# Linear attention stage: rests on GpSimd, transposes back a step later, query copy ahead of the key exponential

### Which function is being tuned?

```python
def _L0_xattn_ref(x, context, Wq, Wkv, Wout, b_out, g):      # x is layernormed by the caller
    scale = DIM_HEAD ** (-0.5)
    q = jnp.einsum('oc,bcn->bon', Wq, x)
    kv = jnp.einsum('oc,bcn->bon', Wkv, context)
    k, v = jnp.split(kv, 2, axis=1)
    q = jax.nn.softmax(split_heads(q), axis=-2) * scale
    k = jax.nn.softmax(split_heads(k), axis=-1)
    v = split_heads(v)
    ctx = jnp.einsum('bhdn,bhen->bhde', k, v)
    out = jnp.einsum('bhde,bhdn->bhen', ctx, q)
    out = jnp.einsum('oc,bcn->bon', Wout, out.reshape(b, h * e, n)) + b_out[None, :, None]
    mean = jnp.mean(out, axis=1, keepdims=True)
    var = jnp.var(out, axis=1, keepdims=True)
    return (out - mean) * jax.lax.rsqrt(var + 1e-05) * g
```

### What does the change do?

VectorE's two subtractions for the context and two for the normed x go to GpSimd, each to another step; GpSimd waits for its own latest query multiplication ahead of them. The norm runs a step earlier on GpSimd, the normed x a step earlier on VectorE and its rounding a step earlier on ScalarE. The variance and the scaling come at the head of step 6. The transposes back of tile t - 1 move from step 7 to step 0 of the next span, behind the key context, and the addition to x from step 0 to step 1. ScalarE copies the transposed queries out ahead of the key exponential. TensorE waits for the split input of one sequence at a time, at steps 0 and 4, where it waited for both at step 0; a new semaphore lead protects the normed x, a single buffer.

```diff
@@ -1745,27 +1745,50 @@
                 pool.wait_ge(s["rstd2"], t + 1)
                 nc.gpsimd.tensor_tensor(dev[:, :, :], dev[:, :, :], per_channel(crstd), ALU.mult).then_inc(s["z"], 1)
 
+            def context_rest(t, u, b):
+                pool.wait_ge(s["cs_hi"], t * 2 + b + 1)
+                nc.gpsimd.tensor_tensor(cs[other(b), u, b, :], cx[own(b), u, :], cs[own(b), u, b, :].bitcast(F32),
+                                        ALU.subtract).then_inc(s["cs_lo"], 1)
+                pool.wait_ge(s["cs_lo"], t * 2 + b + 1)
+
+            def normed_rest(t, u, b):
+                pool.wait_ge(s["xs_hi"], t * 2 + b + 1)
+                nc.gpsimd.tensor_tensor(xs[other(b), u, b, :], xln[own(b), :], xs[own(b), u, b, :].bitcast(F32),
+                                        ALU.subtract).then_inc(s["xs_lo"], 1)
+                pool.wait_ge(s["xs_lo"], at("xs_lo", t * 2 + b + 1))
+
             def step(t, u, j, ahead, new, mid, old, older):
+                if j == 6 and old:
+                    scaled(t - 1)
                 if j == 0 and mid:
                     queries(t, u, UN - 1)
                 if j and new:
                     queries(t + 1, 1 - u, j - 1)
-                if j == 3 and ahead:
+                if j == 2 and ahead:
                     norm(t + 2, u)
+                if j in (3, 4, 5, 7) and ahead:
+                    pool.wait_ge(s["q"], (t + 1) * UN + j)
+                if j in (3, 4) and ahead:
+                    context_rest(t + 2, u, j - 3)
+                if j in (5, 7) and ahead:
+                    normed_rest(t + 2, u, (j - 5) // 2)
                 if j == 4 and old:
                     squares(t - 1)
-                if j == 6 and old:
-                    scaled(t - 1)
 
             for b in range(2):
                 nc.gpsimd.memset(kc[other(b), b, :], 0.0).then_inc(s["kz"], 1)
             pool.wait_ge(s["kz"], 2)
+            for b in range(2):
+                context_rest(0, 0, b)
             norm(0, 0)
+            pool.wait_ge(s["rstd"], 1)
+            for b in range(2):
+                normed_rest(0, 0, b)
...
             def normed(t, u):
                 dve.wait_ge(s["rstd"], t + 1)
+                dve.wait_ge(s["xs_lo"], at("xs_lo", t * 2))
                 nc.vector.tensor_scalar(xln[:, :], c.X[:, t, :], mv[:, u, 0:1], rstd[:, u:u + 1],
                                         ALU.subtract, ALU.mult).then_inc(s["xln"], 1)
-
-            def normed_rest(t, u):
-                for b in range(2):
-                    dve.wait_ge(s["xs_hi"], t * 2 + b + 1)
-                    nc.vector.tensor_tensor(xs[other(b), u, b, :], xln[own(b), :], xs[own(b), u, b, :].bitcast(F32),
-                                            ALU.subtract).then_inc(s["xs_lo"], 1)
-
-            def context_rest(t, u):
-                for b in range(2):
-                    dve.wait_ge(s["cs_hi"], t * 2 + b + 1)
-                    nc.vector.tensor_tensor(cs[other(b), u, b, :], cx[own(b), u, :], cs[own(b), u, b, :].bitcast(F32),
-                                            ALU.subtract).then_inc(s["cs_lo"], 1)
...
             def step(t, u, j, ahead, new, mid, old, older):
-                if j == 0 and older:
+                if j == 1 and older:
                     add(t - 2)
+                if j == 6 and old:
+                    variance(t - 1)
                 if new:
                     key_max(t + 1, 1 - u, j)
...
                 if j == 3 and ahead:
-                    context_rest(t + 2, u)
-                if j == 4 and ahead:
                     normed(t + 2, u)
-                if j == 6 and ahead:
-                    normed_rest(t + 2, u)
-                if j == 6 and old:
-                    variance(t - 1)
...
                 if j and new:
                     query_exp(t + 1, 1 - u, j - 1)
+                if mid:
+                    queries_out(t, j)
                 if new:
                     key_exp(t + 1, 1 - u, j)
-                if mid:
-                    queries_out(t, j)
                 if j == 2 and ahead:
                     context_rounded(t + 2, u)
-                if j == 5 and ahead:
+                if j == 4 and ahead:
                     normed_rounded(t + 2, u)
...
             def key_logits(t, u, j):
 
-                if j == 0:
-                    pe.wait_ge(s["cs_lo"], t * 2 + 2)
+                if j % KC == 0:
+                    pe.wait_ge(s["cs_lo"], t * 2 + j // KC + 1)
...
             def query_logits(t, u, j):
 
+                if j % KC == 0:
+                    pe.wait_ge(s["xs_lo"], at("xs_lo", t * 2 + j // KC + 1))
                 if j == 0:
-                    pe.wait_ge(s["xs_lo"], t * 2 + 2)
                     pe.wait_ge(s["qsub"], at("qsub", t * UN - 1))
...
             def back(t):
 
                 pe.wait_ge(s["z"], t + 1)
-                pe.wait_ge(s["mtev"], at("mtev", t * 4 + 4))
...
-                if j == 7 and old:
-                    if mid:
-                        pe.wait_ge(s["mtev"], at("mtev", t * 4 + 2))
-                    back(t - 1)
+                if j == 0 and older:
+                    pe.wait_ge(s["mtev"], at("mtev", t * 4 - 2))
+                    back(t - 2)
...
             spans(pe, step)
+            pe.wait_ge(s["mtev"], at("mtev", LAST * 4 + 4))
+            back(LAST)
```

More of the change, by code:

```diff
@@ L1655, in stage_linear @@
         block = ctx.enter_context(nc.Block())
-        LEAD = {"kexp": 1, "qsub": 3, "ktev": 1, "qdev": 1, "tk": 16, "kcev": 1, "mtev": 1, "dev": 1}
+        LEAD = {"kexp": 1, "qsub": 3, "ktev": 1, "qdev": 1, "tk": 16, "kcev": 1, "mtev": 1, "dev": 1, "xs_lo": 1}
         def at(name, count):
@@ L1767, in _ @@
         def _(dve):
-            for x in ("qsub", "mtev", "dev"):
+            for x in ("qsub", "mtev", "dev", "xs_lo"):
                 dve.sem_inc(s[x], LEAD[x])
@@ L1893, in _ @@
             centred_weights()
-            context_rest(0, 0)
             dve.wait_ge(s["x0"], 16)
@@ L1897, in _ @@
             normed(0, 0)
-            normed_rest(0, 0)
             spans(dve, step, loaded=True)
```

### What did one profiled run look like?

The page is one execution under the profiler, slowest core; times in us unless marked ns, Lnnn a source line. Parts: engine busy times, 40 slices in busy tenths (PEclk is TensorE's granted clock), DMA queues, the critical chain, the costliest instruction groups (busy, mean ns, idle before and its releaser), DMA issues. The chain is left out here.

```text
span 3661.6 us, 52046 instructions
## 1 busy us (share of the span) xinstructions
PE 3331.0 (91%) x17696; PEld 2740.6 (75%) x17696; DVE 1992.6 (54%) x3287; ACT 1226.7 (34%) x2630; POOL 1048.6 (29%) x795
## 2 busy tenths in 40 slices
PE   5999778888877889999999999978999999999977
PEld 4888656666665658888888888756788888888744
DVE  6434388888846654444554444555544444444543
ACT  2222156666532223333333333312333333333311
POOL 1223233343420223233333323223412222132120
PEclk8999979999988889999999999988999999999967
DMA  4333410000001111111111111000111111111001
GB/s 140 99 102 94 123 47 13 17 11 17 9 10 48 58 31 45 49 37 46 37 32 49 37 49 37 12 9 26 53 49 37 52 54 37 49 37 55 15 15 46
DMA packets 169706, 163.17 MB, mean 45 GB/s; under 512 B 11600, under 2 KB 143312, under 8 KB 163104
## 3 DMA queue, kind: packets, MB, share of 16 engines
q1 hardware_dynamic: 169632, 162.23, 14.4%
HBM read 123.40 MB, written 38.80 MB: 44 GB/s over the span
## 5 line engine op out<-in xcount | busy, mean ns | idle before, releaser
L864 DVE TENSOR_TENSOR X<-X,at_ps_wo 128x512 f32<-128x512 f32 x256 | 175.9, 687 | 730.4 <-PE at_ps_wo L720 730.4
L720 PE MATMUL at_ps_wo<-at_wo_hi,at_ot_hi 128*128 128x512 f32 x1024 | 427.8, 418 | 19.3 <-DVE at_ot_lo L852 19.3
L609 POOL TENSOR_TENSOR at_prob<-at_prob,at_rc 128x1024 f32<-128x1024 f32 x64 | 121.8, 1903 | 1082.3 <-DVE at_rc L896 1082.3
L664 PE MATMUL at_ps_q<-at_xt_hi,at_wq_hi 128*128 128x512 f32 x1024 | 427.6, 418 | 2.8 <-DVE at_xt_lo L841 2.8
L664 PE MATMUL at_ps_q<-at_xt_lo,at_wq_hi 128*128 128x512 f32 x1024 | 405.9, 396 | 0.0
L664 PE MATMUL at_ps_q<-at_xt_hi,at_wq_lo 128*128 128x512 f32 x1024 | 405.2, 396 | 0.0
L785 ACT CAST at_ot_hi<-at_ps_pv 128x512 fp32r<-128x512 f32 x256 | 150.1, 586 | 761.1 <-PE at_ps_pv L707 760.7
L720 PE MATMUL at_ps_wo<-at_wo_hi,at_ot_lo 128*128 128x512 f32 x1024 | 400.8, 391 | 0.0
L720 PE MATMUL at_ps_wo<-at_wo_lo,at_ot_hi 128*128 128x512 f32 x1024 | 399.9, 391 | 0.0
L684 PE MATMUL at_ps_sc<-at_k,at_q 128*128 128x64 f32 x2048 | 349.5, 276 | 0.0
L684 PEld LDWEIGHTS at_ps_sc<-at_k,at_q 128*128 128x128 f32 x2048 | 302.3, 191 | 18.4 <-ACT at_q L773 0.5
(11 more groups left out here) (284 smaller groups left out, 7037.1 us busy)
## 6 DMA issues: line engine op xcount, KB each, us to landing
at_v_raw<-v_scratch SPq DMA_DIRECT2D x256, 128.0 KB, 3.0
v_scratch<-kv_vsb SPq DMA_DIRECT2D x32, 512.0 KB, 3.6
kT_scratch<-kv_kts SPq DMA_DIRECT2D x32, 512.0 KB, 4.1
at_wq_raw<-wq_dram SPq DMA_DIRECT2D x16, 1024.0 KB, 5.1
at_k<-kT_scratch SPq DMA_DIRECT2D x64, 256.0 KB, 2.7
at_wo_raw<-wo_dram SPq DMA_DIRECT2D x16, 1024.0 KB, 5.3
kv_kts<-wkv_dram SPq DMA_DIRECT2D x4, 1024.0 KB, 5.7
kv_ct<-ctxT_dram SPq DMA_DIRECT2D x16, 256.0 KB, 4.4
```

Of the source, the lines that this page charges most:

```text
L609: nc.gpsimd.tensor_tensor(half, half, over_keys(rc[:, :]), ALU.mult).then_inc(s["prob"], 1)
L664: mm = nc.tensor.matmul(q_ps[h % 2][:, :, :], w[:, r, h, :], x[:, r, 512 * (j % SLOTS):512 * (j % SLOTS) + 512], start=r == 0 and i == 0, ...
L720: mm = nc.tensor.matmul(wo_ps[:, :], x[:, t % 2, h, :], w[:, h, :], start=h == 0 and i == 0, stop=h == GROUP - 1 and i == 2)
L864: nc.vector.tensor_tensor(tile, tile, wo_ps[:, :], ALU.add).then_inc(s["xacc"], 1)
```

### How long did it take before?

| | before |
|---|---|
| median of 3 runs | 3660.62 us |
| the profiled execution: its own time, its span | 3663.27 us, 3661.6 us |
| mean granted TensorE clock | 0.945 |
| busy in the whole span: TensorE, VectorE, ScalarE, GpSimd | 3331.0, 1992.6, 1226.7, 1048.6 us |
| linear stage: start of the first and last query multiplication (128, eight to a tile) | 473.9 us, 1042.7 us |
| the query multiplications between 560 and 840 us | 61 |

### What happened to the run time?

The edit saved 2.2% of the run time.

The changed kernel takes 3577.94 us (median of 4 runs, 3576.3 to 3588.49) beside 3660.9 us before (4 runs): a ratio of 0.9783, with a 95% interval of 0.9767 to 0.9798. It is faster, and near the low end of the range that was given.

The account below looks back on a forecast made before the run. It took TensorE to bound the linear attention stage: 38.2 us of transposes waits, 12 of query copy waits and 18 of slow clock, less 10 for new waits, gain 58 us: 3602 us, range 3576 to 3630.

Parts of the forecast that it names:

- the reason it put first: Linear stage: transposes back moved to the next step 0, when the scaled deviation is long ready; 38.2 us of waits go.
- The fourth: Linear stage: TensorE's waits for the transposes back, 38.2 us over 14 tiles, counted as gone in full.
- The step that put the gain on the place of the transposes back: Transposes back taken to the next step 0, the scaled deviation then long ready: 38.2 us of TensorE waits go.
- The term for the query copies: TensorE's waits for ScalarE's copies of the transposed queries: 12 of 20.7 us counted, copy put ahead of the key exponential.
- The slow clock: Lower TensorE clock behind each gap in the linear stage: some 1.5 us each, 21 us over 14 tiles, 18 counted.
- The 10 us taken back for new waits: Steps without outputs: VectorE needs 3 to 4 us, TensorE 2.7, logits banks come free late; 10 us off the gain.
- the 19 that were given: GpSimd in the linear stage: four more operations near 1.04 us keep its busy time under 19 us.
- The strongest way to the other side: Gapless TensorE granted less clock, mean 0.95 to 0.82 in the linear stage: about 3670 us; slower overall given 0.06.

### Why was the prediction right on the whole, and where it was wrong?

The prediction said faster, 3602 us with 3576 to 3630; the kernel took 3577.94 us, 83 us less than before. The direction was right, and so was TensorE as the engine that bounds. The sum gave only 58 us, the range held by 2 us, and the reason it put first is not the main cause. Three of its terms were too cautious in the same direction: 8.7 us for the query copies, 4.1 for the clock, 10 for new waits that did not come. With them the sum is 81 us. The fourth, 38.2 us for the transposes back, came true as a number by another cause than the one it was counted for, and that is luck.

**The main cause is that VectorE lost the four rests**, the subtractions of the rounded inputs. It did 31.1 us of work for a tile of 36.7 and does 27.3 now, in a tile of 31.1. With the rests moved and no other part of the change that doesn't follow from them, the kernel took 3607.32 us: 56 of the 83 us. TensorE's waits for the transposes back fell from 38.2 to 16.8 us in it, and those for the query copies from 20.7 to 1.0 (while 6.2 us came in for the copies of the key context). The early variance and scaling, with the transposes moved, brought it to 3595.2 us, and the order of the query copy to 3577.94. The other way round, with the rests put back on VectorE and all other parts of the change kept, the kernel took 3667.45 us, a ratio of 1.0023 to the kernel before. That run overstates the rests, as the early variance then stands in the way of a VectorE that is late: with the rests left where they were and the transposes back moved as the only change, it was 3623.13 us, the best of the kernels here that have the rests on VectorE.

The trace of the kernel before shows how dear the rests were there. The moment VectorE had delivered a reciprocal and begun its first rest, GpSimd began the multiplication that waited for it. First the timeline of the kernel before (start us, us) with the pair of rests in one row, then the second of the pair by itself, then all the context rests by their source line (min/median/max ns):

```profile
652.74 2.14 DVE L1790 TENSOR_TENSOR lin_cs<-lin_ctx,lin_cs 64x512 fp32r<-64x512 f32 x2
652.79 1.54 POOL L1735 TENSOR_TENSOR lin_q<-lin_q,lin_qrcp 128x512 f32<-128x512 f32 x1 [2.68 <-DVE lin_qrcp L1810]
```

```profile
653.46 1.42 DVE L1790 TENSOR_TENSOR lin_cs<-lin_ctx,lin_cs 64x512 fp32r<-64x512 f32 x1
```

```profile
L1790 DVE TENSOR_TENSOR lin_cs<-lin_ctx,lin_cs x32: 685/688/1423, 462.1 to 986.8; 64x512 fp32r<-64x512 f32 x32
```

The first rest takes 0.69 us, the second 1.42, the pair 2.14, and the GpSimd operation 1.54 where 1.04 is usual: they hinder each other, and two such pairs took 4.3 us a tile. The Trainium skill, "SBUF — State Buffer", section "Who interferes with whom", says that a VectorE instruction with two SBUF inputs contends with a GpSimd instruction that reads SBUF, for a shared pair of ports that is locked and not divided, and that the order of issue decides who is blocked. These rows agree: the first rest, begun 0.05 us ahead of the multiplication, took its usual time, the multiplication behind it took 0.50 us more, and the second rest, begun in the middle of the multiplication, 0.73 more. By these rows some 1.5 of the 4.3 us a tile were hindrance, an estimate. How much of the gain is this hindrance and how much the mere work was not measured apart.

**The step that put the gain on the place of the transposes back failed.** It counted 38.2 us for those waits, as gone because they stand a step later. With the transposes moved and nothing else, the kernel took 3623.13 us (ratio 0.9895), and TensorE waited 23.2 us, 1.5 us a tile, at the first key logits of a span for VectorE to free their bank, where it had waited 4.3 before: half of the 38.2 came back there. With the transposes put back into step 7 and all else as changed, the kernel took 3576.08 us, no more than with the move: once VectorE is relieved and variance and scaling are first in step 6, the scaled deviation is ready 0.45 us before TensorE asks for it in step 7. Move and early variance stand in for each other; with neither, only the rests moved, the wait was 16.8 us over 14 tiles. The wait came mostly from a late VectorE, and the later place alone hid only half of it.

**The term for the query copies was too small, and its reason was half of it.** 12 of 20.7 us were counted, for the new order on ScalarE; all 20.7 went. But with only the rests moved and the copy in its old place, 1.0 us of them was left. They come up again when TensorE does not wait for the transposes either: with all of the change but the new order on ScalarE the kernel took 3595.2 us, 17 us more, with 14.7 us of waits for query copies and 7.0 for the copies of the key context (1.0 in the changed kernel).

**The slow clock was right in kind and somewhat too small in size.** 18 us were counted. In the linear stage the same 3152 matmuls took 534.4 us before and 512.3 after, 22.1 us less, and the granted clock between 560 and 840 us rose from 0.96 to 1.00. Per gap the 1.5 us were too much where it was measured apart. Three extra squarings on GpSimd, in a kernel without gaps, made TensorE wait 2.74 us for the transposes in 13 tiles and less in three; the stage took 42.5 us more of idle time and 19.1 us more of busy time, 1.2 us a gap. Moving the transposes alone in the kernel before took away its 14 gaps, and 17.5 us of busy time with them, also 1.2 to 1.3 a gap. It is a mean: behind 11 of 13 long gaps in the kernel before, and behind 7 of 13 with the squarings, a logits matmul of the next step took over 0.6 us where 0.48 is usual, and behind the others none did. The Trainium skill, "TensorE: Matmul & The Clock Gate", section "Why this matters for your kernels", advises against idle gaps between bursts of matmuls, because the clock falls back, and speaks of gaps somewhat longer than these. The runs here differ from it in that: 2.74 us cost clock, and with only the rests moved even gaps of 1.2 us had such slow matmuls behind 6 of 13.

**The 10 us taken back for new waits were wrong.** In the changed kernel TensorE waits 7.1 us in all, in 7 waits, for the key exponential to free a logits bank (7.8 us in 6 before), and the rests on GpSimd hold it once, for 3.7 us, at the start (3.4 for VectorE's before). VectorE does fall behind the logits, by up to 3.4 us, but the lag is back under 0.4 us twice in each tile. GpSimd took the rests without harm: 163.36 us of 280 are 18.2 us a tile, under the 19 that were given. Summed up: 38.2 and 20.7 us of waits and 22.1 us of clock are 81.0 us, beside 84.3 us by which the stage became shorter.

**The strongest way to the other side didn't come.** It had TensorE's clock fall to 0.82 when no gaps are left; it stood at 1.00 in the stretch where TensorE is busy for 278.76 of 280 us.

### What carries over to other kernels?

When the bounding engine waits for an engine that is 85% busy (VectorE before), look at which of that engine's operations delay everything behind them, before moving the one wait that shows: of a wait hidden by reordering half came back at the next buffer, while taking 4.3 us a tile off the late engine cut the bounding engine's idle time in the stage from 87.0 to 45.9 us, with neither of the two large waits moved. Undo each part of a joint change alone and also do it alone; here the parts don't add up (the move is worth 36 us alone and nothing in company), and a run with one part undone can cost more than the part brings. And count a regular gap on TensorE with the slow clock behind it, 1.2 us on average for each gap of 2.8 us here; read it from the busy time of the stage, as the busy time of the unchanged blocks differed by up to 8 us between profiles.

### What did the runs show of the hardware that was not expected?

A VectorE subtraction of two SBUF operands, 64x512, took 0.69 us alone and 1.42 when it began beside a running GpSimd multiplication; that multiplication went from 1.04 to 1.54 us when it began beside a running subtraction. The same subtraction takes 1.27 us on GpSimd (median 1.272 us of 32), more than its 128x512 multiplication at 1.04; a rest costs GpSimd nearly twice what it costs an undisturbed VectorE, and the change gains in spite of it. TensorE held the high clock level through 280 us in which it was idle for 1.2 us.
